# Scores of two attention prologues formed as columns, with the values left in PSUM

### What is the reference?

```python
h = jnp.maximum(_layernorm(x, axis=-1), 0.0)
x = x + _L0_gnn_ref(h, adj, ...)
h = jnp.maximum(_layernorm(x, axis=-1), 0.0)
x = x + _L1_gnn_ref(h, adj, ...)
...
# layer 0 (layer 1 is alike, with one W for the scores and the values)
W1h, W2h, W3h = h @ W1.T + b1, h @ W2.T + b2, h @ W3.T + b3      # (n, heads, c)
s1 = jnp.einsum('nhc,hc->nh', W1h, a1)
s2 = jnp.einsum('nhc,hc->nh', W2h, a2)
e = jax.nn.leaky_relu(s1[:, None, :] + s2[None, :, :], 0.2)
e = jnp.where(adj[:, :, None] == 1, e, NEG)
att = jax.nn.softmax(e, axis=1)
h_prime = jnp.einsum('ijh,jhc->ihc', att, W3h)
```

### What does the change do?

Scores are formed as columns: for each block one matmul with hT as the stationary side and 2H moving columns, into two banks. VectorE adds the bias and writes s2 and s1 columns; the maximum goes over the columns, through a transpose on TensorE, and is broadcast by a matmul. Shifts and exponentials are done once for all 64 blocks. The s1 columns are transposed on TensorE, copied by ScalarE and stored by one DMA. The values are made by fours of blocks into six PSUM banks, where a one-row matmul has put the bias first, and `product` reads them from PSUM; V32 and its copies are gone. The first adjacency loads wait for the last of the new value matmuls.

```diff
@@ -124,23 +124,22 @@
         x_all = r.take(f32, NB, D)
-        r.at = tail
-        V32 = r.take(f32, NB, 128 + 2 * H1)
         stat = r.take(f32, 2, NB)
+        s1_cols = r.take(f32, NB * H1)
         bexp = r.take(f32, NB, H1, 2)
+        rows_sb = r.take(f32, NB * H1 // P, P)
...
+        def s_bank(n):
+            return bank[4 + n]
+
+        VB = 6
+
+        def v_bank(u):
+            return bank[u % VB]
...
-            sync.wait_ge(p.s["rows_copied"], N // 512)
-            for i in range(IB):
-                sync.dma_start(s1_rows[p.l].rearrange("h (c i n) -> i h c n", i=IB, n=P)[i],
-                               rows_sb[p.H:2 * p.H, i * NCH * P:(i + 1) * NCH * P].rearrange("h (c n) -> h c n", n=P)
-                               ).then_inc(p.s["rows_stored"], 16)
+            sync.wait_ge(p.s["rows_copied"], 1)
+            sync.dma_start(s1_rows[p.l].rearrange("h (q n) -> (h q) n", n=P).rearrange("(m q) n -> q m n", q=P),
+                           rows_sb[:, 0:NB * p.H // P, :]).then_inc(p.s["rows_stored"], 16)
...
@@ -419,14 +423,32 @@
                     dve.wait_ge(p.s["rstd_done"], g - 1)
                     nc.vector.tensor_tensor(x_all[:, s, :], x_all[:, s, :], bc(stat[:, 1, s], D), ALU.mult).then_inc(p.s["y_done"], 1)
 
-            for q in range(4):
-                dve.wait_ge(p.s["rows_copied"], (q + 1) * N // 2048)
-                last = nc.vector.reduce_max(rowmax[0:2 * H, q:q + 1], rows_sb[0:2 * H, q * N // 4:(q + 1) * N // 4], axis=AX.X)
-            chain(last)
-            nc.vector.reduce_max(rowmax[0:2 * H, 4:5], rowmax[0:2 * H, 0:4], axis=AX.X).then_inc(p.s["max_found"], 1)
+            dve.wait_ge(p.s["hT_copied"], NB // 4)
             nc.vector.reduce_sum(hsum[:, N // 512:N // 512 + 1], hsum[:, 0:N // 512], axis=AX.X).then_inc(p.s["hsum_done"], 1)
+
+            s1v = s1_cols[:, 0:NB * H].rearrange("p (h c i) -> p i c h", i=IB, c=NCH)
+            for n in range(2):
+                dve.wait_ge(p.s["cols_in_psum"], n + 1)
+                v = s_bank(n)[:, 0:NB * H].rearrange("p (i c k) -> p i c k", i=IB // 2, c=NCH)
+                s2v = s2_all[:, n * NB // 2:(n + 1) * NB // 2, 0:H].rearrange("p (i c) h -> p i c h", c=NCH)
+                for o, dst in ((0, s2v), (H, s1v[:, n * IB // 2:(n + 1) * IB // 2])):
+                    bias = ball[p.l][:, 128 + o:128 + o + H].unsqueeze(1).unsqueeze(1).to_broadcast([P, IB // 2, NCH, H])
+                    last = nc.vector.tensor_tensor(dst, v[:, :, :, o:o + H], bias, ALU.add)
+                last.then_inc(p.s["cols_read"], 1)
+            dve.wait_ge(p.s["cols_read"], 2)
+            nc.vector.reduce_max(colmax[:, 0:H], s2_all[:, :, 0:H].rearrange("p b h -> p h b"), axis=AX.X).then_inc(p.s["colmax_done"], 1)
+            dve.wait_ge(p.s["colmax_in_psum"], 1)
+            nc.vector.reduce_max(rowmax[0:H, 0:1], bank[7][0:H, 128:256], axis=AX.X).then_inc(p.s["max_found"], 1)
             dve.wait_ge(p.s["max_in_psum"], 1)
-            chain(nc.vector.tensor_copy(Smax[:, 0:H], bank[6][:, 0:H]))
+            chain(nc.vector.tensor_copy(Smax[:, 0:H], bank[7][:, 256:256 + H]))
+            S = Smax[:, 0:H].unsqueeze(1).to_broadcast([P, NB, H])
+            z, m = zrow[:, :, 0:H], mrow[:, :, 0:H]
+            nc.vector.tensor_tensor(dexp[:, :, 0:H], s2_all[:, :, 0:H], S, ALU.subtract).then_inc(p.s["shifted"], 1)
+            chain(nc.vector.tensor_tensor(z.rearrange("p (i c) h -> p i c h", c=NCH), s1v,
+                                          Smax[:, 0:H].unsqueeze(1).unsqueeze(1).to_broadcast([P, IB, NCH, H]), ALU.add))
+            chain(nc.vector.scalar_tensor_tensor(out=m, in0=z, scalar=SLOPE, in1=z, op0=ALU.mult, op1=ALU.max))
+            nc.vector.scalar_tensor_tensor(out=Ci[:, :, 0:H], in0=z, scalar=SLOPE, in1=m, op0=ALU.mult, op1=ALU.subtract)
+            nc.vector.tensor_tensor(Ai[:, :, 0:H], z, m, ALU.subtract).then_inc(p.s["shifted"], 1)
 
             dve.wait_ge(p.s["sumv_in_psum"], 1)
             if p.l == 1:
@@ -440,54 +462,28 @@
 
                 if g >= XS:
                     dve.wait_ge(p.s["lo_done"], g - XS + 1)
+                dve.wait_ge(p.s["v_in_psum"], g // 2 + 1)
                 bl = slice(g * XG, (g + 1) * XG)
                 o = xf_view(p, g).rearrange("p (b h t) k -> p b h t k", h=H, t=2)
-                Vv, _, _ = p.views(g * XG, (g + 1) * XG)
+                V = v_bank(g // 2)[:, g % 2 * XG * P:(g % 2 + 1) * XG * P].rearrange("p (b h d) -> p b h d", b=XG, h=H)
                 for t in range(2):
-                    nc.vector.tensor_tensor(o[:, :, :, t, 0:HD], Vv.rearrange("p b (h d) -> p b h d", h=H),
-                                            bc(bexp[:, bl, 0:H, t], HD), ALU.mult)
+                    nc.vector.tensor_tensor(o[:, :, :, t, 0:HD], V, bc(bexp[:, bl, 0:H, t], HD), ALU.mult)
                 nc.vector.tensor_copy(o[:, :, :, :, HD], bexp[:, bl, 0:H, :]).then_inc(p.s["xf_ready"], 1)
 
-            def cut(q):
-
-                dve.wait_ge(p.s["b_exp"], 2 * (q + 1))
-                for g in range(q * GQ, q * GQ + 2):
-                    product(g)
-                for g in range(q * GQ, (q + 1) * GQ + (q == 3)):
-                    if g + 2 < (q + 1) * GQ:
-                        product(g + 2)
-                    if g < 4 * GQ:
-                        o, xs = xf_view(p, g), xparts(p, g)
-                        dve.wait_ge(p.s["hi_done"], g + 1)
-                        nc.vector.tensor_tensor(o, o, xs[:, :, 0, :], ALU.subtract).then_inc(p.s["rest1"], 1)
-                    if g >= 1:
-                        o, xs = xf_view(p, g - 1), xparts(p, g - 1)
-                        dve.wait_ge(p.s["mid_done"], g)
-                        nc.vector.tensor_tensor(xs[:, :, 2, :], o, xs[:, :, 1, :], ALU.subtract).then_inc(p.s["lo_done"], 1)
-
-            bias2 = ball[p.l][:, 0:p.VW].unsqueeze(1).to_broadcast([P, 2, p.VW])
-            for q in range(4):
-                for t in range(q * QB // 2, (q + 1) * QB // 2):
-                    dve.wait_ge(p.s["v_in_psum"], t + 1)
-                    nc.vector.tensor_tensor(V32[:, 2 * t:2 * t + 2, 0:p.VW],
-                                            bank[t % 4][:, 0:2 * p.VW].rearrange("p (b n) -> p b n", b=2),
-                                            bias2, ALU.add).then_inc(p.s["v_copied"], 1)
-                dve.wait_ge(p.s["v_copied"], (q + 1) * QB // 2)
-                bl = slice(q * QB, (q + 1) * QB)
-                _, s2v, s1v = p.views(q * QB, (q + 1) * QB)
-                S = Smax[:, 0:H].unsqueeze(1).to_broadcast([P, QB, H])
-                z, m = zrow[:, bl, 0:H], mrow[:, bl, 0:H]
-
-                nc.vector.tensor_tensor(dexp[:, bl, 0:H], s2v, S, ALU.subtract)
-                chain(nc.vector.tensor_tensor(z, s1v, S, ALU.add))
-                nc.vector.tensor_copy(s2_all[:, bl, 0:H], s2v)
-                chain(nc.vector.scalar_tensor_tensor(out=m, in0=z, scalar=SLOPE, in1=z, op0=ALU.mult, op1=ALU.max))
-                nc.vector.scalar_tensor_tensor(out=Ci[:, bl, 0:H], in0=z, scalar=SLOPE, in1=m,
-                                               op0=ALU.mult, op1=ALU.subtract)
-                nc.vector.tensor_tensor(Ai[:, bl, 0:H], z, m, ALU.subtract).then_inc(p.s["shifted"], 1)
-                if q >= 1:
-                    cut(q - 1)
-            cut(3)
+            dve.wait_ge(p.s["b_exp"], 2)
+            for g in range(2):
+                product(g)
+            for g in range(4 * GQ + 1):
+                if g + 2 < 4 * GQ:
+                    product(g + 2)
+                if g < 4 * GQ:
+                    o, xs = xf_view(p, g), xparts(p, g)
+                    dve.wait_ge(p.s["hi_done"], g + 1)
+                    nc.vector.tensor_tensor(o, o, xs[:, :, 0, :], ALU.subtract).then_inc(p.s["rest1"], 1)
+                if g >= 1:
+                    o, xs = xf_view(p, g - 1), xparts(p, g - 1)
+                    dve.wait_ge(p.s["mid_done"], g)
+                    nc.vector.tensor_tensor(xs[:, :, 2, :], o, xs[:, :, 1, :], ALU.subtract).then_inc(p.s["lo_done"], 1)
 
         def pro_act(p):
             H, HD, K = p.H, p.HD, p.K
@@ -509,13 +505,7 @@
                     nc.scalar.activation(hT[:, t * 512:(t + 1) * 512], bank[t % 4][:, :], ACT.Relu,
                                          accum_out=hsum[:, t:t + 1]).then_inc(p.s["hT_copied"], 1)
 
-            def rows_out(g):
-                for t in range(g * BT, (g + 1) * BT):
-                    act.wait_ge(p.s["rows_in_psum"], t + 1)
-                    nc.scalar.activation(rows_sb[0:2 * H, t * 512:(t + 1) * 512], bank[4 + t % 2][0:2 * H, :], ACT.Identity,
-                                         bias=bias_col[p.l][0:2 * H, :]).then_inc(p.s["rows_copied"], 1)
-
-            for g in range(LG + 4):
+            for g in range(LG + 3):
                 if g < LG:
                     squares(g)
                 if g == 2 and p.l == 0:
@@ -523,39 +513,29 @@
                         weights_act(l)
                 if g == 3:
```

(139 more changed lines are left out.)

### What does the profiler show before the change?

The page is one execution under the profiler, slowest core; times in us unless marked ns, Lnnn a source line. Parts: engine busy times, 40 slices in busy tenths (PEclk is TensorE's granted clock), DMA queues, the critical chain, the costliest instruction groups (busy, mean ns, idle before and its releaser), DMA issues.

```text
span 4187.9 us, 128665 instructions
## 1 busy us (share of the span) xinstructions
PE 3793.7 (91%) x53730; PEld 3358.1 (80%) x53730; DVE 3739.4 (89%) x3767; ACT 3600.8 (86%) x3361; POOL 844.0 (20%) x1042
## 2 busy tenths in 40 slices
PE   4599999999999996389999999999899999999994
PEld 2599999999999995278888788888788887788883
DVE  7877777777677777999999999999999999999998
ACT  4777777777777874599999999999999999999994
POOL 3154555555545554000000000000000000000000
PEclk8799999999999998699999999999999999999997
DMA  2878778878887883267777777777677777777776
GB/s 50 85 96 106 107 98 106 105 105 100 108 102 102 104 105 99 68 222 244 261 244 253 233 242 256 249 256 246 227 253 249 256 246 244 238 250 255 247 246 214
DMA packets 454807, 762.03 MB, mean 182 GB/s; under 512 B 18444, under 2 KB 170894, under 8 KB 441934
## 3 DMA queue, kind: packets, MB, share of 16 engines
q1 hardware_dynamic: 306764, 664.32, 47.9%
q0 software_dynamic: 139232, 78.40, 24.1%
q10 hardware_dynamic: 8226, 10.95, 1.1%
HBM read 871.76 MB, written 83.17 MB: 228 GB/s over the span
## 4 chain that ended last, share of the span: by engine, by line
PE 36%; ACT 19%; DVE 13%; issue 13%; POOL 11%; DMA 7%; SPq 1%; DVEq 0%; ACTq 0%; POOLq 0%
ACT work L980 19%; PE bank L843 15%; PE bank L1149 14%; PE bank L1142 6%; DMA work<-in_adj 5%; DVE work L1011 2%; DVE work L998 2%; POOL work L682 2%; POOL rec L913 1%; POOL w L904 1%; DVE work L447 1%; POOL work L902 1%; POOL work L903 1%; DVE Xt L466 1%; DVE work L462 1%
## 5 line engine op out<-in xcount | busy, mean ns | idle before, releaser
L980 ACT ACTIVATE work<-work,s_all 128x2048 int8<-128x2048 f32 x1216 | 2305.2, 1996 | 32.0 <-PE bank L1149 30.7
L1149 PEld LDWEIGHTS bank<-Xt,work 128*128 128x128 fp8e4 x32768 | 1536.1, 97 | 185.0 <-issue 117.6
L1149 PE MATMUL bank<-Xt,work 128*128 128x102 bf16 x32768 | 1574.1, 208 | 72.3 <-DVE work L1011 71.2
L843 PE MATMUL bank<-Xt,work 128*128 128x195 bf16 x16384 | 1437.8, 248 | 76.7 <-DVE work L785 57.9
L843 PEld LDWEIGHTS bank<-Xt,work 128*128 128x128 fp8e4 x16384 | 1414.1, 98 | 100.4 <-issue 98.2
L1011 DVE TENSOR_TENSOR work<-work 128x2048 int32<-128x2048 int32 x512 | 1166.4, 2278 | 9.4 <-ACT work L980 9.0
L998 DVE TENSOR_SCALAR work<-work,s_all 128x2048 fp8e4<-128x2048 f32 x832 | 1036.6, 1277 | 1.6 <-PE bank L1149 1.2
L1142 PE MATMUL bank<-Xt,work 128*128 128x408 bf16 x4096 | 831.3, 344 | 50.7 <-PEq L1126 36.4
L693 ACT ACTIVATE work<-work,s_all 128x512 int8<-128x512 f32 x896 | 561.6, 714 | 115.0 <-PE bank L843 114.6
L693 ACT ACTIVATE work<-Xt,s_all 128x512 int8<-128x512 f32 x896 | 561.4, 714 | 111.9 <-PE bank L843 110.3
L1142 PEld LDWEIGHTS bank<-Xt,work 128*128 128x128 fp8e4 x4096 | 367.8, 96 | 317.6 <-issue 56.0
(11 more groups left out here) (111 smaller groups left out, 1457.6 us busy)
## 6 DMA issues: line engine op xcount, KB each, us to landing
work<-adjT SPq DMA_DIRECT2D x512, 1024.0 KB, 5.4
work<-in_adj POOLq DMA_DIRECT2D x256, 256.0 KB, 14.0
adjT<-work SPq DMA_DIRECT2D x64, 1024.0 KB, 5.0
work<-s_rows SPq DMA_DIRECT2D x32, 1024.0 KB, 8.2
work<-x_dram SPq DMA_DIRECT2D x16, 512.0 KB, 7.0
Xt<-s_rows ACTq DMA_DIRECT2D x8, 512.0 KB, 5.1
work<-s_rows ACTq DMA_DIRECT2D x8, 512.0 KB, 5.2
x_in<-in_x POOLq DMA_DIRECT2D x64, 64.0 KB, 21.9
```

The costliest lines, as they stand in the source:

```text
L843: last = nc.tensor.matmul(bank[n][:, t * PARTS * K0:(t + 1) * PARTS * K0], m[k % SLOTS][:, h, j // PAIR, i * P:(i + 1) * P, j % PAIR], X0[ ...
L980: last = nc.scalar.activation(mask8[k % SLOTS][:, :, j // PAIR, :, j % PAIR].bitcast(i8), s1, ACT.Sign, bias=s2_all[:, k * GJ1 + j, h:h + 1])
L1149: last = nc.tensor.matmul(acc[:, n * M1:(n + 1) * M1], mask8[k % SLOTS][:, i % WIDE, j // PAIR, i // WIDE * P:(i // WIDE + 1) * P, j % PAI ...
```

### What were the times without the change?

| | |
|---|---|
| time, median of 3 | 4191.48 us |
| time of the profiled execution | 4189.58 us |
| its span | 4187.9 us |
| busy PE | 3793.7 us (91%) |
| busy DVE (VectorE) | 3739.4 us (89%) |
| busy ACT (ScalarE) | 3600.8 us (86%) |
| busy POOL (GpSimd) | 844.0 us (20%) |

### What was expected?

The prediction took VectorE's chain to bound each prologue after normalisation. About 20 + 21 us saved, less about 4 for product waits and 6 for loop starts and score tail, gave net 31 us: 4160 us, range 4148 to 4172.

### What happened to the run time?

New time over old: 1.0036, so close to no change.

The changed kernel takes 4205.3 us (median of 5, 4199.05 to 4217.38) against 4191.92 us for the kernel before (4189.28 to 4194.1). The ratio, estimated from all these runs, is 1.0036 of the time before, 95% interval 1.0025 to 1.0047. The kernel became slower by 0.36%, where 31 us less had been forecast. The profiled execution took 4199.05 us.

What follows compares the result with a forecast made beforehand.

Steps and rivals of the forecast that it cites:

- one chain: Each prologue, between barriers: a single chain, on VectorE from the end of normalisation; the change acts there, not in main stages.
- The pause from scores to first product: Both prologues, last score to first product: estimated to remain 5 us in the first, 7 us in the second.
- 25 + 28 us before: Old kernel's breaks for maximum, PSUM copies and score operations: 25 us in the first prologue, 28 us in the second.
- 41: Both prologues: dropping the copies and doing scores once saves about 20 + 21 us, before anything is taken back.
- The tail of the scores: Prologues, end of score work: allowed 6 us together with waits at the start of each loop.
- reading PSUM costs the products nothing: Product loops: PSUM reads as fast as SBUF products, 0.34 us per copy against two products in 0.67.
- The four us allowed for the products' waits: Product loops: added wait per product, up to 0.1 us x 64, about 4 us.
- The way to slower that was named: Product loops: lower-clock TensorE takes about 6 us per bank, products wait 128 us, total about 4280 us; slower chance 0.02.

### Why was the prediction wrong?

The main cause of the measured outcome: in the first prologue the early adjacency loads of layer 0, which must wait until the value matmuls have read hT, the transposed input, were pushed from 112.3 to 132.0 us. GpSimd issues them and needs 30.5 us from the first issue to the barrier. So the first barrier opened at 162.5 us, 23.8 us after VectorE had finished. With those two loads alone made to wait for just the value banks that they overwrite, the kernel fell from 1.0036 to 0.9971 of the time before (4173.6 us), and the idle time at the barrier from 23.76 to 0.37 us; with nothing but late loads put into the kernel before, that rose to 1.0046 (4203.9 us).

Why the last value bank (a PSUM bank with the values of four blocks) came so late is read from the traces: TensorE made the 16 banks without a break, about 4.0 us each at a granted clock of 1.2 GHz, 2.0 us of it the one-row bias matmul, and so ended at 131.66. The bank that it filled last had been free since the 20th product, at 110.5. With the bias rows left out and the loads sooner, the last bank ended at 107.9. That this would also have saved the barrier with the loads' wait unchanged was not run.

Step by step:

- The prediction took VectorE's chain for the whole of each prologue from the end of normalisation on ("one chain") and added up what leaves it. That failed. The chain names only what ended last; before the change GpSimd's loads were through about 3 us ahead of it (an estimate: 112.3 and the 30.5 us, against 145.7) and stood in no row of the sum. The diff did touch their wait: it is the line with the halved count.
- The pause from scores to first product was forecast as 5 and 7 us and measured as 7.6 (65.82 to 73.42) and 10.55. The steps were the forecast ones; what was left out is that TensorE makes the first value bank, 4.0 us of it, ahead of the transposes of the maxima, as its program has them. With 25 + 28 us before, 35 us were saved and not 41.
- The tail of the scores was mis-sized: together with the waits at the start of the loops it was allowed 6 us. TensorE took 3.21 us for a group's columns at 1.2 GHz where it had taken 1.81 to 1.89 us for its rows, and 1.81 us for its transposes where it had taken 1.02. The last score came 8.1 us later in the first prologue (57.71 to 65.82) and 8.7 us later in the second, counted from the store of x1, the output of layer 0: 16.8 us in all. That ate about half of the saving.
- That reading PSUM costs the products nothing was right: the two multiplications of a product take 0.65 us there, 0.67 before. The four us allowed for the products' waits were 2 us: 32 products, with their splitting into bf16 parts, took 64.9 us in the second prologue, about as before, and 65.6 in the first, 2.5 more.
- The way to slower that was named was a bank in about 6 us at the lower clock, with products that wait for it. The lower clock came, but a bank took 4.0 us, about VectorE's own pace for its two products, so that it cost the loops little. What it did delay, the last bank and the loads behind it, was not in that sum. That sum was also twice too large: a bank serves two products, so 2 us a bank are 64 us over 32 banks and not 128.

The terms close: 35 us saved, less 16.8 for the score tail, less 2 for the loops, is 16 us of gain in the prologues' own work (6.7 and 9.4); less 23.4 us more at the barrier (23.76 against 0.37) and 2 us in the main stages, it is a loss of 9 us, as in the profiled execution (4187.9 to 4197.2). The medians are 13 us apart. With the loads made to wait only for the banks they overwrite, the change is worth about 12 us here, still less than half of the forecast: that rest of the miss is mainly the pause and the score tail.

### What carries over to other kernels?

When a change moves the last use of a buffer, look for who waits to overwrite it: a transfer with little room ahead of a barrier can cost more than the work that was saved (here 23.4 us against 16). Before adding up what leaves the critical chain, list for each other engine when it reaches the next barrier, and how far ahead of the chain that is. Where matmuls are made smaller, price them with their weight loads and at both clock levels that the trace shows.

### What did the runs show of the hardware?

TensorE was busy without a gap (10.00 of 10 us) from 40 to 60 us of the changed kernel and yet granted 1.2 GHz, after transposes and column matmuls of 4 moving columns; with two 512-column matmuls per group put among the same ones it kept the upper level, 2.4 GHz, through the scores, by its durations (transposes 0.93 us for eight, 1.81 without). The record of the clock can be wrong: in the run whose early loads waited only for the banks they overwrite it says 1.00 for all of 40 to 60 us, while the durations are those of the lower level, 1.81 us for eight transposes. The columns are the stretch and its length in us, busy us and count of TensorE's matmuls, its weight loads, VectorE, ScalarE and GpSimd, then granted clock, DMA share and GB/s:

```profile
40.00:50.00 10.00, 10.00 (x50) 10.00 (x50) 9.37 (x11) 4.87 (x10) 8.56 (x4) 1.00 0.00 0
50.00:60.00 10.00, 10.00 (x49) 10.00 (x50) 0.01 (x1) 2.75 (x8) 0.00 (x0) 1.00 0.00 0
```

Fifty matmul records in 10 us, as many as in the changed kernel at a recorded 0.50. The Trainium skill, in the page TensorE: Matmul & The Clock Gate, section "Part 1: The HAM clock gate", warns that on trn2 the trace's events of the clock gate have been observed to be unreliable and are to be cross-checked. This trace agrees: 1.00 is recorded beside durations of the lower level. A one-row float32 matmul of 512 columns took 2.00 us at the lower level, as long as the four value matmuls of a whole bank (2.01 us). And the drain of GpSimd at the barrier of the changed kernel lasted as long as its transfers ran: it ended 27.09 us after the last issue on the chain, at 162.49, and the DMA share fell from 1.20 to 0.09 between 158 and 162 us. Whether the barrier could open ahead of them was not tried.
